# One block per half for routing, experts and collecting in a macaron MoE kernel

**Profile.** The page is one execution under the profiler, slowest core; times in us unless marked ns, Lnnn a source line. Parts: engine busy times, 40 slices in busy tenths (PEclk is TensorE's granted clock), DMA queues, the critical chain, the costliest instruction groups (busy, mean ns, idle before and its releaser), DMA issues. The chain is left out here.

```text
span 1221.7 us, 23840 instructions
## 1 busy us (share of the span) xinstructions
PE 909.3 (74%) x7371; PEld 731.0 (60%) x7371; DVE 801.6 (66%) x2399; ACT 401.4 (33%) x740; POOL 462.3 (38%) x572
## 2 busy tenths in 40 slices
PE   2898989108999923769999999689797611999990
PEld 1456768107999922446666666447676601999980
DVE  5499997405555548768888886559999622555543
ACT  1742221002332302525555556563232100233320
POOL 1000078752555553323333334000027772355550
PEclk9889799557999965869999999779789755999995
DMA  8995001103323230542111220000001001322216
GB/s 150 181 232 153 1 19 37 39 17 86 105 69 90 72 119 20 163 123 55 54 54 53 60 64 13 0 1 1 1 1 35 31 26 39 95 86 77 79 45 206
DMA packets 106646, 84.01 MB, mean 69 GB/s; under 512 B 18287, under 2 KB 95831, under 8 KB 105041
## 3 DMA queue, kind: packets, MB, share of 16 engines
q1 hardware_dynamic: 88160, 66.08, 21.2%
q0 software_dynamic: 9216, 12.40, 3.2%
q10 hardware_dynamic: 9200, 4.66, 1.4%
HBM read 42.74 MB, written 46.73 MB: 73 GB/s over the span
## 5 line engine op out<-in xcount | busy, mean ns | idle before, releaser
L946 POOL DMA_INDIRECT answers<-prodQ,answer_at x160 | 155.4, 971 | 190.5 <-DVE prodQ L921 144.7
L841 PE MATMUL pair<-prodQ 128*128 128x256 f32 x640 | 158.9, 393 | 2.8 <-DVE prodQ L889 2.8
L639 PEld LDWEIGHTS pair<-ident,prodV 128*128 128x128 f32 x1088 | 131.6, 198 | 46.5 <-DVE prodV L566 38.3
L716 POOL DMA_INDIRECT queue<-Z,put_at x128 | 141.9, 1109 | 41.2 <-issue 37.8
L851 PE MATMUL bank<-prodQ 128*128 128x128 f32 x1280 | 156.0, 275 | 0.0
L639 PE MATMUL pair<-ident,prodV 128*128 128x128 f32 x1088 | 142.0, 287 | 18.5 <-DVE prodV L566 18.5
L1107 DVE TENSOR_REDUCE kT<-bank 128x3 f32<-128x384 f32 x256 | 134.8, 552 | 30.4 <-PE bank L1099 23.4
L851 PEld LDWEIGHTS bank<-prodQ 128*128 128x128 f32 x1280 | 149.7, 192 | 0.1
L879 ACT ACTIVATE prodQ<-pair 128x1024 f32<-128x1024 f32 x80 | 81.9, 1024 | 187.5 <-PE pair L841 187.4
L1345 POOL TENSOR_SCALAR_AFFINE_SELECT prodV<-prodV 128x512 f32<-128x512 f32 x128 | 81.5, 637 | 141.0 <-ACT prodV L1470 140.8
L841 PEld LDWEIGHTS pair<-prodQ 128*128 128x128 f32 x640 | 119.8, 198 | 18.3 <-issue 2.4
(11 more groups left out here) (209 smaller groups left out, 1784.0 us busy)
## 6 DMA issues: line engine op xcount, KB each, us to landing
queue<-blank SPq DMA_DIRECT2D x2, 5280.0 KB, 36.1
prodQ<-queue SPq DMA_DIRECT2D x80, 132.0 KB
answers<-blank SPq DMA_DIRECT2D x2, 4096.0 KB, 29.2
prodQ<-in_L_ffn_moe_w_dram SPq DMA_DIRECT2D x32, 256.0 KB, 3.0
prodQ<-q_parts SPq DMA_DIRECT2D x33, 128.0 KB
V<-answers SPq DMA_DIRECT2D x16, 256.0 KB, 6.8
kT<-answers ACTq DMA_DIRECT2D x16, 256.0 KB, 7.7
q_parts<-kT SPq DMA_DIRECT2D x16, 192.0 KB, 2.6
```

The lines of the kernel that those rows point to most:

```text
L639: ins = pe.matmul(pO[:, a * P:(a + 1) * P], prodV[a][:, t, :], ident[:, :], start=(t == 0), stop=(t == s))
L716: pool.indirect_dma_start(queue, bass.IndirectOffsetOnAxis(ap=put_at[k][:, j:j + 1], axis=0), Z2[:, j, :], None, bounds_check=E * CAP - 1, ...
L841: ins = pe.matmul(st_ps[b][:, :, :].rearrange("p a c -> p (a c)")[:, f * CH:(f + 1) * CH], w1s[u][:, f * P:(f + 1) * P], xeT[b], start=Tru ...
L946: pool.indirect_dma_start(answers, bass.IndirectOffsetOnAxis(ap=answer_at[q % NCH][:, a:a + 1], axis=0), ye[q % 2][:, a * D:(a + 1) * D], ...
```

**Timings so far.**

- median of 3 runs: 1216.17 us (1215.88 to 1221.2)
- the profiled execution, its own time: 1224.32 us
- its span in the profile: 1221.7 us
- TensorE busy: 909.3 us (74%)
- VectorE busy: 801.6 us (66%)
- GpSimd busy: 462.3 us (38%)
- ScalarE busy: 401.4 us (33%)
- granted TensorE clock, 300 to 438 us and 1055 to 1192 us (experts): 1.00 of full speed
- the same, 234 to 278 us and 989 to 1032 us (end of routing, hand-over): 0.50
- TensorE busy in 300 to 438 us: 134.25 of 138 us
- TensorE busy in 234 to 278 us: 0.00 of 44 us
- scatter to `queue`, issue to landing: 2.2 us median
- VectorE memset of `H2` at the head of collecting, first half: 3.47 us

**Computes.**

```python
x = x + 0.5 * _L0_ffn_ref(_layernorm(x), ...)
x = x + _L0_attn_ref(_layernorm(x), ...)
x = x + 0.5 * _L0_ffn_ref(_layernorm(x), ...)

# the mixture of experts inside _L0_ffn_ref: N = 4096 tokens, 8 experts, top 2, cap = 1280 slots each
hidden_after_attn = hidden_states + attn_out @ proj_weight.T
x = _ln(hidden_after_attn, ln2_weight, ln2_bias).reshape(-1, H)
probs = softmax(x @ router_weight)
top_p, top_i = top_k(probs, 2)
top_p = top_p / sum(top_p)
...
slot = where(keep, sorted_exp * cap + within, N_EXP * cap)
padded_tokens = zeros(...).at[slot].set(x[tok_id])[:-1]
...
act = gelu(einsum('ech,ehf->ecf', exp_in, moe_w1), approximate=False)
exp_out = einsum('ecf,efh->ech', act, moe_w2)
weighted = exp_out * padded_probs[:, None]
moe = zeros((N, H)).at[padded_ids].add(weighted)
return hidden_after_attn + moe.reshape(S, B, H)
```

**Modification.** The bodies of the three blocks become functions, and one block calls them one after the other on each engine, so that the two barriers between routing, experts and collecting are gone. In their place are waits on data: SyncE waits for all scatters to `queue` before the first chunk's load, and SyncE and ScalarE wait for all scatters to `answers` before they read it. GpSimd no longer waits for its own scatters to `queue`. The weights of expert 0 are loaded once the last product of the inner attention has been reduced; the weights of expert 1 follow the first two chunks. A Gelu of one column stands ahead of ScalarE's loop. The update of `X` keeps its place in VectorE's program, directly behind `find_places` of the last batch. In the clearing of tiles, each memset counts up a semaphore, and the drain is gone. The arithmetic is unchanged. The diff is shown without the lines that only change their indentation.

```diff
+        gelu_first = sb("gelu_first", [P, 1])
...
-            with nc.Block() as block:
+            def route_sync(sp):
                 if half == 0:
-                    @block.sync
-                    def _(sp):
-                        clear_answers(sp, 0)
...
-                @block.vector
-                def _(dve):
+            def route_vector(dve):
...
-                @block.gpsimd
-                def _(pool):
+            def route_gpsimd(pool):
...
                                     .then_inc(scattered, 16)
-                    pool.wait_ge(scattered, 16 * 2 * NT)
...
-            with nc.Block() as block:
-                @block.sync
-                def _(sp):
+            def experts_sync(sp):
                 for c in credited:
                     sp.sem_inc(c, CREDIT)
-                    with sp.Fori(0, NPAIR) as i:
-                        for u in range(2):
-
-                            sp.wait_ge(y2_ps, done(i * NC2 + (u * NCH - NCH - 1)))
...
+                def load_weights(e, u, n):
+                    sp.wait_ge(y2_ps, done(n - NCH - 1))
+                    sp.dma_start(w1s[u], moe_w1[bass.ds(e, 1), :, :].rearrange("e p f -> p (e f)"))\
+                      .then_inc(w_in[u], 16)
+                    sp.dma_start(w2s[u], moe_w2[bass.ds(e, 1), :, :].rearrange("e (c p) f -> p (e c) f", p=P))\
+                      .then_inc(w_in[u], 16)
+
+                def load_chunk(n, q):
+                    sp.wait_ge(xeT_ps, done(n - 2))
+                    sp.wait_ge(at_ready, done(n - 2))
+                    sp.dma_start(xe[q % 2], queue[bass.ds(n * CH, CH), :].rearrange("(p a) f -> p a f", p=P))\
+                      .then_inc(xe_in[q % 2], 16)
+
+                sp.wait_ge(red_ps, first[S - 1] + n_groups[S - 1])
+                load_weights(0, 0, 0)
+                sp.wait_ge(scattered, 16 * 2 * NT)
+                for c in range(2):
+                    load_chunk(c, c)
+                load_weights(1, 1, NCH)
+                for c in range(2, NC2):
+                    load_chunk(c, c)
+                with sp.Fori(0, NPAIR - 1) as k:
+                    i = k + 1
+                    for u in range(2):
+                        load_weights(i * 2 + u, u, i * NC2 + u * NCH)
+                        for c in range(NCH):
+                            load_chunk(i * NC2 + (u * NCH + c), u * NCH + c)
...
-                @block.scalar
-                def _(act):
+            def experts_scalar(act):
+                act.activation(gelu_first[:, :], eps[:, :], ACT.Gelu)
                 with act.Fori(0, NPAIR) as i:
...
+            def collect_gpsimd(pool):
                 if not last:
                     for m in stack_space[0:2]:
-                            pool.memset(m, 0.0)
+                        pool.memset(m, 0.0).then_inc(cleared, 1)
                     for v in Vp:
-                            pool.memset(v, 0.0)
-                        pool.drain().then_inc(cleared, 1)
-                        pool.wait_ge(cleared, 2)
+                        pool.memset(v, 0.0).then_inc(cleared, 1)
+                    pool.wait_ge(cleared, 6)
...
+            def wait_for_answers(engine):
+                for u in range(2):
+                    engine.wait_ge(ye_out[u], NPAIR * NCH * 32)
+
+            def collect_scalar(act):
+                wait_for_answers(act)
                 for j in range(0, NT, PIECE):
                     act.dma_start(rows[1][:, j:j + PIECE, :], by_choice[1][:, j:j + PIECE, :])\
                        .then_inc(got[j // PIECE], 16)
...
+            def collect_sync(sp):
+                wait_for_answers(sp)
...
+            with nc.Block() as block:
+                @block.sync
+                def _(sp):
+                    route_sync(sp)
+                    experts_sync(sp)
+                    collect_sync(sp)
 
                 @block.vector
                 def _(dve):
+                    route_vector(dve)
+                    experts_vector(dve)
+                    collect_vector(dve)
...
```

More of the change, by code:

```diff
@@ new lines, in route_tensor, with reduce_heads, to_columns, sum_pv @@
+            def route_tensor(pe):
+                def reduce_heads(s):
+                    pe.wait_ge(prod_ready, s + 1)
+                    for g in range(n_groups[s]):
+                        n = first[s] + g
+                        if n >= 2:
+                            pe.wait_ge(red_sb, n - 1)
+                        for j in range(units(s, g)):
+                            u = 4 * g + j
+                            ins = pe.matmul(banks[n % 2][32 * j:32 * j + 32, :], select[:, :],
+                                            prodQ[s % 2][:, 2 * u:2 * u + 2, :].rearrange("p t b -> p (t b)"),
+                                            start=True, stop=True)
+                        ins.then_inc(red_ps, 1)
+                def to_columns(s):
+                    for g in range(n_groups[s]):
+                        n = first[s] + g
+                        m = 32 * units(s, g)
+                        pe.wait_ge(red_sb, n + 1)
+                        if n >= 2:
+                            pe.wait_ge(sc_ready, n - 1)
+                        for c in range(4):
+                            ins = pe.transpose(banks[2 + n % 2][:, c * P:c * P + m],
+                                               reduced[n % 2][0:m, c * P:(c + 1) * P], ident[0:m, 0:m])
+                        ins.then_inc(tr_ps, 1)
+                def sum_pv(s, a):
+                    pe.wait_ge(pv_ready, 2 * s + a + 1)
+                    if a == 0 and s:
+                        pe.wait_ge(o_sb, s)
+                    for t in range(s + 1):
+                        ins = pe.matmul(pO[:, a * P:(a + 1) * P], prodV[a][:, t, :], ident[:, :],
+                                        start=(t == 0), stop=(t == s))
+                    ins.then_inc(pv_used, 1)
+                def project(s):
+                    pe.wait_ge(o_sb, s + 1)
+                    if s:
+                        pe.wait_ge(added, s)
+                    for a in range(HALVES):
+                        pe.matmul(pY[:, a * P:(a + 1) * P], attnT[s % 2][:, a * P:(a + 1) * P],
+                                  WpT[:, :], start=True, stop=False)
+                        ins = pe.matmul(pY[:, a * P:(a + 1) * P], ident[:, :], H2[:, HALVES * s + a, :],
+                                        start=False, stop=True)
+                    ins.then_inc(y_ps, 1)
+                def route(m):
+                    for g in range(BATCH[m][0] // 4, BATCH[m][1] // 4):
+                        pe.wait_ge(z2_ready, g + 1)
+                        if g:
+                            pe.wait_ge(z2T_ready, g)
+                        for k in range(4):
+                            ins = pe.transpose(pz2[:, k * P:(k + 1) * P], Z2[:, 4 * g + k, 0:D], ident[:, :])
+                        ins.then_inc(z2T_ps, 1)
+                        pe.wait_ge(z2T_ready, g + 1)
+                        at = 4 * g - BATCH[m][0]
+                        if at == 0 and m:
+                            pe.wait_ge(lg_copied, m)
+                            pe.wait_ge(ranks_copied, m)
+                        for k in range(4):
+                            ins = pe.matmul(plog[:, (at + k) * E:(at + k + 1) * E],
+                                            stageT[g % 2][:, k * P:(k + 1) * P],
+                                            Wr[:, :], start=True, stop=True)
+                        ins.then_inc(lg_ps, 1)
+                def rank(m):
+                    pe.wait_ge(picked_ready, m + 1)
+                    pe.wait_ge(counted_before, m + 1)
+                    a, b = BATCH[m]
+                    mine = picked[:, a:b, :].rearrange("p n e -> p (n e)")
+                    out_ = plog[:, P:P + (b - a) * E]
+                    pe.matmul(out_, beforeb[:, :], mine, start=True, stop=False, skip_group_check=True)
+                    for d in range(1, b - a):
+                        pe.matmul(out_[:, d * E:], onesb[:, :], mine[:, 0:(b - a - d) * E], start=False, stop=False,
+                                  skip_group_check=True)
+                    pe.matmul(out_, onesb[:, :], bcast(picked_before[:, :], 1, b - a), start=False, stop=True,
+                              skip_group_check=True).then_inc(ranks_ps, 1)
+                for i in range(LAGS):
+                    if i < S:
+                        reduce_heads(i)
+                    if 0 <= i - 3 < S:
+                        sum_pv(i - 3, 0)
+                    if i < S:
+                        to_columns(i)
+                    due(RANK, i, rank)
+                    if 0 <= i - 3 < S:
+                        sum_pv(i - 3, 1)
+                    due(ROUTE, i, route)
+                    if 0 <= i - 4 < S:
+                        project(i - 4)
@@ new lines, in route_gpsimd @@
+            def route_gpsimd(pool):
+                chain = Chain(pool, queue_own)
```

(178 more changed lines are left out.)

558 lines of the change are left out of this document (184 added, 374 removed).

**Predicted.** At both edges the last indirect DMA, the barrier and the next stage's first loads set the time. Gains of 14 + 12 less 9 us made 17, from 1216 to 1199 us, range 1190 to 1207.

**Effect.** New time over old: 0.9837, so faster.

The changed kernel takes 1197.21 us in the median (1195.4 to 1199.91), the kernel before 1217.35 us beside it; the ratio is 0.9837 with a 95% interval of 0.9812 to 0.9863, so the change makes the kernel 20 us or 1.6% faster. The two profiled executions are further apart, 1221.7 and 1195.0 us of span, because that of before was longer than any of its timed ones (1224.32 us of time).

What follows compares the result with a forecast made beforehand.

Steps and rivals of the forecast that it cites:

- The barrier ahead of the experts: Routing to experts: without the barrier TensorE's first transpose comes at 271.5 instead of 278.44 us, 7 us gained in each half.
- The scatter's landing: Last scatter to the queue: it lands about 2.2 us behind its issue's end at 266.3, so SyncE loads at 268.5.
- the chunk's load: Start of the experts: the load takes 3.2 us, as measured behind two weight loads, before the first transpose.
- That the sooner weights give nothing: Start of the experts: loading weights earlier gives nothing more, since they ended no wait of TensorE.
- The table's part of the step: Start of the experts: the earlier Gelu table gives nothing more, since it ended no wait of TensorE.
- The barrier behind the experts: Experts to collecting: the reload can go at 441.0 instead of 446.97 us, 6 us gained in each half.
- The price of the update of X: Routing: 4.42 us of VectorE beside GpSimd's scatters stretches them on the path, 4 us lost in each half.
- The 1 us for VectorE's memset beside the last scatters: First half, last scatters to the answers: VectorE's 3.5 us memset runs beside them, charged 1 us.
- The feared loss of clock: Experts: shorter pauses lower the clock from 1.00 to 0.9, costing 30 us, kernel at 1229 us; slower given 0.03.
- the sum of 17 us: Whole kernel: 14 us routing to experts plus 12 us experts to collecting, less 9 us given back.

**Why the prediction was right on the whole, and which of its steps were wrong.**

The time was forecast at 1199 us, 17 us below the 1216 us of before, and the kernel takes 1197.21, 20 us below. The main cause of the outcome is the one forecast, the two barriers around the experts stage that are gone; most of what they cost was GpSimd's drain (an instruction that every engine runs at a block's end, ahead of the barrier) behind its indirect DMAs, which the forecast did not name. With the barrier behind the experts put back alone, the kernel took 1205.48 us and its reload came 8.27 us behind the last scatter instead of 1.21; with the one ahead of them put back alone, 1204.52 us. The drain took 5.28 us in the routing's block and 6.59 us in the experts' block, in both halves, while the other engines stood at the barrier. With GpSimd's drain at 0.05 us or less, the end of the collecting's block held up the attention by only 1.25 us.

**The barrier ahead of the experts was right in kind and too small.** It was put at 7 us in each half, and the hand-over shrank from 12.13 to 3.32 us and from 12.97 to 3.38: 8.8 and 9.6 us. Two terms were mis-sized. The scatter's landing was counted as 2.2 us behind the end of its issue, but the profile's 2.2 us run from the start of the issue, which itself takes 0.97; the next load went out 1.17 us behind the end. And the chunk's load was put at the 3.2 us that it took behind two weight loads; with those out of its way it took 2.15. The second half, taken to be like the first, had 0.8 us more to give, since the chunk's load had taken 4.0 us there. (The forecast's own terms put the transpose at 271.7 us and not at 271.5, which the rounding to 7 us hides.)

**That the sooner weights give nothing was wrong.** The step looked only for a wait of TensorE for weights, and there was none. But the weights stood ahead of the first chunk in SyncE's order, and TensorE did wait for that chunk. With the weights loaded late again the hand-over took 5.66 and 5.45 us, 2.3 and 2.1 more, and the kernel took 0.9912 and, in another kernel, with the early table kept, 0.9897 of the kernel before, against 0.9837. Of that rise 4.4 us are seen at the hand-overs; 3 to 5 us more are open, and in one of the two profiled executions 4.0 us lay in a stage that the edit does not touch. The table's part of the step was right: its 1.28 us lie beside TensorE's second chunk, and the Gelu behind it is over before its result is needed. The Trainium skill, on its page ScalarE: Activation LUTs, § What ACT_TABLE_LOAD costs, gives about 1283 ns for such a load, which the trace's 1.28 us bear out.

**The barrier behind the experts** was put at 6 us in each half and measured 7.0 in each, by the same error on the landing.

**The price of the update of X was right at the hand-overs.** The update (VectorE's `X = 0.5*H2 + X`, moved by the change to beside GpSimd's scatters) was put at 4 us in each half. VectorE's 4.43 us lay over a scatter to the queue, which took 5.12 us where its neighbours take 0.97; from the last logits to the last scatter it took 3.2 and 4.4 us longer. With the update moved to the collecting, where GpSimd only clears tiles, 3.1 and 4.0 us of that went, and the profiled span fell from 1195.0 to 1188.4 us. By the medians (1193.11 against 1197.21 us) the gain was 4.1 us and by the ratios 5.5, less than those edges make. The page SBUF — State Buffer of the Trainium skill, § Who interferes with whom, has the rule: a VectorE instruction with two inputs in SBUF contends with a GpSimd instruction that reads SBUF, and not with one that only writes it. The trace agrees on both sides: the scatter, which reads its places from SBUF, was held until 0.84 us behind the update's end, and two memsets of GpSimd beside the moved update took 6.96 us, as they do without it.

**The 1 us for VectorE's memset beside the last scatters** was not there: both scatters under it took 0.97 us.

**The step that was missing** is where the drain goes when the barriers are gone. The forecast took the barrier for a wait that vanishes. But the merged block still ends in a barrier, and GpSimd's drain is paid there, 6.6 us from 451.3 us on; in the kernel before, the collecting's block had no indirect DMA in it. The attention's first instruction waited 7.00 us instead of 1.25. As VectorE's memset was out of the way sooner, which gave back 0.5 us, the reload to that instruction grew by 5.3 us, from 23.38 to 28.67. With the barrier behind the experts put back, it was 23.32 again, and the drain at the collecting's end took 0.04 us. In the second half GpSimd has nothing to clear, and its drain, from 1175.1 us, is over at 1181.7, while VectorE's sums run until 1190.3.

**The feared loss of clock** did not come: in 300 to 430 us of the changed kernel the granted clock is 1.00, and the experts take 158.15 and 160.27 us from the first transpose to the last scatter, against 160.32 and 160.46.

So it was partly luck that the sum of 17 us held, as the errors went both ways: 6.4 us too little at the four hand-overs (32.4 instead of 26), 1.4 us too much for the stretchings (7.6 instead of 8 for the update and 1 for the memset), and 5.3 us of drain left out. The measured edges make 19.5 us, and the medians differ by 20.1.

**What to carry to other kernels.**

Before costing the removal of a barrier, read the drains in the rows of the block's end: one engine's drain may be nearly the whole price, and if it follows that engine's indirect DMAs it is not removed but moved to the next block end, so ask what covers it there. When a stage waits for its first load, look at what stands ahead of that load in its queue, even if nothing waits for those transfers themselves. And an instruction that fills another engine's idle time is free only if it does not touch what the busy engine needs: here 4.4 us of VectorE under GpSimd's scatters cost 3 to 4 us in each half, and nothing under its memsets; that it delayed VectorE's own sums cost nothing in the first half only because GpSimd's drain was still running.

**What the runs showed of the hardware that I had not expected.**

GpSimd's drain takes 5.28 us behind the scatters to `queue` (64 in each half) and 6.59 us behind those to `answers` (80 in each half). It is not a wait for the landing, since it takes as long when begun after it, and it is paid once: a second drain behind it took 0.04 us although 20.5 us of memsets lay between them. Where no indirect DMA went before, as at the end of the first block of either half, it took 0.03 us. What makes it long was not tried further.
